# Layer 0's stacked queries loaded for eight heads at a time in place of four

## The chip, the cores and the metric

The kernel runs on all 8 cores of one Trainium2 chip. Each core has a matrix engine (PE, TensorE), a vector engine (DVE), a scalar engine (ACT), GpSimd (POOL), a queue engine (SP, SyncE) that here issues every transfer, and 16 DMA engines. All 8 cores run the same program on other rows, and nothing is exchanged between them. The metric is the device time of the slowest core in microseconds (us).

## What is computed

Two cross-attention blocks follow each other on x (2 x 1024 tokens, width 256, 16 heads of 16) with a context of 77 tokens per batch. Only the first part matters here:

```
# layer 0, attention (x: (2,1024,256); y: (2,77,192))
xn = layernorm(x); yn = layernorm(y)
q = (xn @ Wq) -> 16 heads of 16;   k, v = yn @ Wkv -> 16 heads of 16
attn = softmax(q k^T * 16**-0.5);  x = x + (attn v) @ Wproj + bproj
x = x + gelu(layernorm(x) @ W1 + b1) @ W2 + b2
# layer 1: self attention over the 1024 tokens, cross attention over the
# context, and an MLP of width 1024, each with its layernorm and residual
```

## The kernel before

Each core computes layer 0 for all 1024 tokens of its batch, in two chunks of 512 (`NC` = 2, `CH` = 512), and layer 1 for its own 256 tokens.

**Why queries are "stacked".** Scores are made with bf16 matmuls that must be as exact as fp32. So each query is split into three bf16 parts (`part1` to `part3`, made by ACT, DVE and POOL), and these are stored by SP to a scratch tensor in HBM, `q0_parts[j]` for chunk j (`sp_store`, L1068). Then `queries0(j, m)` reads them back into the tile `STK` in another arrangement: 112 partitions for each head, of which 96 come from one DMA that repeats the parts (L1078 in `sp_load_q`) and 16 from a second, smaller one (L1080). A group of `QUAD` = 4 heads takes one such pair of DMAs: 384 KB and 64 KB. `NQ` = 4 groups make up the 16 heads. `m` counts the two halves of the width, of eight heads each, since a store covers eight heads.

**Units.** The attention works through 8 units (4 groups in each of 2 chunks). Unit u is group u mod 4 of chunk u // 4. `pe_cross_step(pe, C, s)` writes out PE's order in step s: the scores that need row maxima (`scores`, L456) of unit s - 3, the scores from which the maxima are taken (`smax`, L470, two batches of 8 matmuls) of unit s, values (L481) of unit s - 4, and last the transpose (L506) of the maxima of unit s - 1. PE takes these strictly in this order. `smax` of a unit waits in its first batch for the semaphore of that group's pair of DMAs. DVE reduces each batch (L871), POOL splits the maxima (`nparts`), PE transposes them, DVE copies them to `nrow` (L900), and SP sends them into three more partitions of `STK` (`rows0(u)`, L1093), for which `scores` of unit u waits.

**SP's order.** SP issues its transfers one after another in the order in which they are written, and a wait holds back everything behind it:

```
context_keys(); sp_store(sp, (0, 1)); context_stack()
queries0(0, 0); queries0(0, 1)
sp_store(sp, (2, 3))
rows0(0); rows0(1)
queries0(1, 0)
rows0(2)
queries0(1, 1)
```

`sp_store(sp, (2, 3))` stores the parts of chunk 1 (6 DMAs of 128 KB), and `queries0(1, 0)` waits with `sp_stored(2)` until three of these have landed. Layer 1 uses the same helper with eight heads at a time (`queries1`), and `sp_load_k` (L1086 twice, 384 KB each, and L1088, 128 KB) for its keys, again eight heads at a time.

Of the kernel before, what the change touches and what calls it, by code (L numbers as in the profile page):

```python
# [19 lines left out]
NC = S // CH  # L20
TPC = CH // P
CT = D // P
# [4 lines left out]
NQ = HEADS // QUAD  # L27
# [37 lines left out]
def join(eng, st, names):  # L65

    for name in names.split():
        eng.wait_ge(st[name].sem, st[name].start + st[name].total)


def build(nc, x_d, ctx_d, w_d, wm_d, wc_d, cols_d, rows_d, out_d):
    es = ExitStack()
    with es:
        def sb(name, shape, dt):
            return es.enter_context(nc.sbuf_tensor(name, shape, dt))


        def scratch(name, n):
            return nc.dram_tensor(name, [HD, 3, HEADS, n], BF16, kind="Internal").ap()
        q0_parts = [scratch(f"q0_parts_{c}", CH) for c in range(NC)]  # L80
# [11 lines left out]
        STK = sb("STK", [P, NC, HEADS, CH], BF16)  # L92
# [75 lines left out]
        def stage(**totals):  # L168
            out = {}
            for name, total in totals.items():  # L170
                if name not in sems:
                    sems[name] = es.enter_context(nc.semaphore(name))
                    starts[name] = 0
                out[name] = Tally(sems[name], starts[name], total)
                starts[name] += total
            return out
# [68 lines left out]
        def cross(layer, units, n, lag):  # L245
            c = Cross(stage(smax=units * n // 2, maxed=units * n // 2, msplit=4 * units, t_ready=2 * units,
                            t_used=2 * units, mdma0=8 * units, mdma1=8 * units, st=units * n, exped=units * n,
                            pv=units, os=units, recd=units))
            c.layer, c.units, c.n, c.groups, c.exps, c.lag = layer, units, n, n // 2, n, lag
            c.steps = units + lag + 2  # L250

            c.turn = {}
            for s in range(c.steps):
                for what, u in (("out", s - lag - 2), ("rows", s - 1)):
                    if 0 <= u < units:
                        c.turn[what, u] = len(c.turn)
            return c

        stk = [[stage(**{f"stk{q}_{j}": 32}) for q in range(NQ)] for j in range(NC)]
        C0 = cross(0, NQ * NC, TPC, 3)  # L260
        kst = [[stage(**{f"stk{m}_{j}": 48}) for m in range(CT)] for j in range(NC)]
        qst = [[stage(**{f"qstk{m}_{j}": 32}) for m in range(CT)] for j in range(NC)]
# [176 lines left out]
        def q_stack(C, u, rows, i):  # L439

            return STK[0:rows, u // NQ, QUAD * (u % NQ) + i, :]

        def pe_cross_step(pe, C, s):
            n, u = C.n, s - C.lag
            per = C.exps // 2
            hpe = QUAD // C.exps

            def scores(e):
                if e == 0:

                    pe.wait_ge(*C[f"mdma{u % 2}"].at(16 * (u // 2 + 1)))
                k = C.exps * u + e

                pe.wait_ge(*C["exped"].at(k - 1))
                for i in range(hpe * e, hpe * e + hpe):
                    last = nc.tensor.matmul(PS[0:L, 4 + k % 2, (i % hpe) * n * P:(i % hpe + 1) * n * P],  # L456
                                            KSC[0:SKM, QUAD * (u % NQ) + i, :], q_stack(C, u, SKM, i),
                                            start=True, stop=True)
                last.then_inc(C["st"].sem, 1)

            def smax(g):
                q, k = s % NQ, C.groups * s + g
                if g == 0:

                    join(pe, stk[s // NQ][q], f"stk{q}_{s // NQ}")

                pe.wait_ge(*C["maxed"].at(k - 1))
                for j in range(8):
                    i, t = divmod(8 * g + j, n)
                    last = nc.tensor.matmul(PS[:, 2 * (k % 2) + j // 4, (j % 4) * P:(j % 4) * P + L],  # L470
                                            q_stack(C, s, SK, i)[:, t * P:(t + 1) * P],
                                            KSC[0:SK, QUAD * q + i, :], start=True, stop=True)
                last.then_inc(C["smax"].sem, 1)

            def values(v):
                pe.wait_ge(*C["exped"].at(C.exps * (v + 1)))

                pe.wait_ge(*C["os"].at(v))
                for i in range(QUAD):
                    k = C.exps * v + i // hpe  # L480
                    last = nc.tensor.matmul(PS[VW * i:VW * i + VW, 6, 0:n * P],  # L481
                                            VCP[:, 0, QUAD * (v % NQ) + i, :],
                                            PT[0:L, k % EXPS, (i % hpe) * n * P:(i % hpe + 1) * n * P],
                                            start=True, stop=True)
                last.then_inc(C["pv"].sem, 1)

            if 0 <= u < C.units:
                for e in range(per):
                    scores(e)
            if 0 <= s < C.units:  # L490
                smax(0)
            if 0 <= u - 2 < C.units:
                pe_out_transposes(pe, C, u - 2, n, C.turn["out", u - 2])
            if 0 <= u - 1 < C.units:
                values(u - 1)
            if 0 <= s < C.units:
                for g in range(1, C.groups):
                    smax(g)
            if 0 <= u < C.units:
                for e in range(per, C.exps):  # L500
                    scores(e)
            if 0 <= s - 1 < C.units:
                r = s - 1
                pe.wait_ge(*C["msplit"].at(4 * (r + 1)))
                pe.wait_ge(*C["t_used"].at(C.turn["rows", r]))
                nc.tensor.transpose(PS[0:12 * n, 7, 0:P // 2].bitcast(BF16), nparts[:, r % 2, 0:12 * n], identb[:]  # L506
                                    ).then_inc(C["t_ready"].sem, 1)

        def pe_out_transposes(pe, C, u, n, turn):
            pe.wait_ge(*C["os"].at(u + 1))  # L510
            pe.wait_ge(*C["t_used"].at(turn))
            for t in range(n):
                last = nc.tensor.transpose(PS[:, 7, t * P:(t + 1) * P], OS[:, t * P:(t + 1) * P], identf[:])
            last.then_inc(C["t_ready"].sem, 1)
# [556 lines left out]
        def sp_stored(sp, k):  # L1071
            sp.wait_ge(*it[f"stored{k % 4}"].at(48 * (k // 4 + 1)))

        def sp_load_q(sp, dst, src, sem, q, quads=1):

            heads = slice(QUAD * q, QUAD * (q + quads))
            part = src[:, :, heads, :].rearrange("d t (o h) n -> (d t) o (h n)", o=1)
            sp.dma_start(dst[0:6 * HD, heads, :].rearrange("p h n -> p (h n)"),  # L1078
                         part.to_broadcast([3 * HD, 2, part.shape[2]])).then_inc(sem, 16)
            sp.dma_start(dst[6 * HD:SK, heads, :], src[:, 0, heads, :]).then_inc(sem, 16)  # L1080
# [17 lines left out]
        def _(sp):  # L1098
# [22 lines left out]

            def queries0(j, m):
                sp_stored(sp, CT * j + m)
                for q in (2 * m, 2 * m + 1):
                    sp_load_q(sp, STK[:, j], q0_parts[j], stk[j][q][f"stk{q}_{j}"].sem, q)

            def rows0(u):
                j, q = divmod(u, NQ)
# [3 lines left out]
            sp_store(sp, (0, 1))  # L1132
            context_stack()
            queries0(0, 0)
            queries0(0, 1)
            sp_store(sp, (2, 3))
            rows0(0)
            rows0(1)
# [3 lines that stand above are left out]
# [613 lines left out]
```

## Time and profile before

| | us |
|---|---|
| median of 3 runs (lowest, highest) | 283.43 (282.23, 283.46) |
| the profiled execution's own time | 282.3 |
| its span on the slowest core (core 0) | 280.5 |
| spans of the other cores | 273.9 to 280.3 |
| PE busy | 242.4 (86%) |
| DVE, ACT, POOL busy | 153.0, 138.0, 111.0 |

The rest of this document speaks of the stretch from 28 to 60 us, in which layer 0's attention starts. The profile is of core 0 unless a core is named. A time in us is counted from the start of the core's span. A row of the timeline gives start, duration, engine and line, the tile written and read, the number of instructions merged in it, and in brackets how long the engine had been idle before and what ended that.

### The profile page before, as it was taken

To read this page: it belongs to the slowest core of one execution; us is meant where nothing else is said; L and a number is where in the kernel's file an instruction comes from. 1 tells how busy PE (TensorE), PEld (TensorE's weight loads), DVE (VectorE), ACT (ScalarE), POOL (GpSimd) and SP (SyncE) were. 2 spreads that over 40 slices of the span, in tenths; PEclk is the share of its full clock that TensorE was granted. 3 is DMA by queue.
4 is the path that set the end of the run, shared out by engine and by line. 5 is a ranking of instruction groups with operands and counts; after the bars stand their busy time and mean duration, and the time that the engine had idled before them with its cause. 6 is when DMAs were issued, how large, how long until landed. Compare 5 with 4: busy or idle time off the path is not lost.

```text
span 280.5 us, 4846 instructions; the slowest of 8 cores (273.9 to 280.5 us)
## 1 busy us (share of the span) xinstructions
PE 242.4 (86%) x1740; PEld 162.5 (58%) x1740; DVE 153.0 (55%) x307; ACT 138.0 (49%) x266; POOL 111.0 (40%) x180
## 2 busy tenths in 40 slices
PE   7688456989996999999996796999999888899895
PEld 5466332444655898988894253644444444766494
DVE  3285262354565557474626876467775356773532
ACT  1515304376691447446741324578878721353162
POOL 5129656347063069943021212251397843000300
PEclk9979955599996899999999997999999999999999
DMA  6974867425200000000384942535300000000001
GB/s 155 277 267 136 206 206 150 124 78 155 77 0 13 3 2 0 0 1 4 86 194 102 238 101 90 132 101 181 154 3 3 3 0 0 2 2 0 0 4 37
DMA packets 11059, 23.06 MB, mean 82 GB/s; under 512 B 2670, under 2 KB 7867, under 8 KB 10331
## 3 DMA queue, kind: packets, MB, share of 16 engines
q1 hardware_dynamic: 11035, 22.75, 30.2%
q8 instruction: 14, 0.23, 0.3%
q14 instruction: 10, 0.08, 0.1%
HBM read 18.58 MB, written 3.92 MB: 80 GB/s over the span
## 4 chain that ended last, share of the span: by engine, by line
PE 51%; DMA 17%; DVE 10%; SPq 6%; ACT 5%; issue 5%; POOL 3%; DVEq 0%; ACTq 0%; POOLq 0%
DMA VWT<-weights 6%; PE PS L357 6%; PE PS L565 5%; PE PS L358 5%; PE PS L359 5%; PE PS L539 4%; PE PS L524 3%; DMA PARTS<-weights_mlp 3%; PE PS L481 3%; PE PS L456 3%; DMA QS<-q_parts 3%; DVE XTL L797 2%; DMA q_parts<-PARTS 2%; PE PS L409 2%; PE PS L408 2%
## 5 line engine op out<-in xcount | busy, mean ns | idle before, releaser
L737 ACT ACTIVATE PTG<-PS 128x512 f32<-128x512 f32 x64 | 34.8, 597 | 6.1 <-PE PS L539 5.8
L942 DVE TENSOR_REDUCE nmax<-PS 128x2 f32<-128x1024 f32 x25 | 30.4, 1221 | 11.6 <-PE PS L524 11.6
L823 DVE TENSOR_TENSOR GHL<-PTG,GHL 128x512 fp32r<-128x512 f32 (+1 forms) x24 | 17.3, 720 | 26.5 <-ACT GHL L687 26.5
L357 PE MATMUL PS<-XTH,WH 128*128 128x512 f32 (+1 forms) x72 | 27.7, 384 | 3.2 <-DVE XTL L797 3.2
L994 POOL TENSOR_SCALAR var_eps<-mv 128x4 f32<-128x4 f32 (+1 forms) x8 | 2.2, 269 | 68.9 <-DVE mv L772 68.9
L358 PE MATMUL PS<-XTH,WL 128*128 128x512 f32 (+1 forms) x72 | 26.4, 366 | 0.0
L359 PE MATMUL PS<-XTL,WH 128*128 128x512 f32 (+1 forms) x72 | 26.3, 366 | 0.0
L524 PE MATMUL PS<-STK,QS 112*128 112x512 bf16 x64 | 23.4, 389 | 3.2 <-DVE X L831 1.5
L539 PE MATMUL PS<-QS,STK 115*128 115x256 bf16 x128 | 23.7, 278 | 2.2 <-DVE nmax L942 2.1
L704 ACT ACTIVATE PTG<-PS 77x512 f32<-77x512 f32 x32 | 17.3, 591 | 13.0 <-PE PS L456 12.8
L871 DVE TENSOR_REDUCE nmax<-PS 128x8 f32<-128x616 f32 x16 | 12.4, 797 | 18.3 <-PE PS L470 17.9
L565 PE MATMUL PS<-PTG,VWT 128*32 128x256 f32 x256 | 20.9, 398 | 1.7 <-ACT OS L694 1.3
L682 ACT ACTIVATE PTG<-PS,colv 128x512 f32<-128x512 f32 (+1 forms) x24 | 14.8, 616 | 14.8 <-PE PS L359 13.2
L1023 POOL TENSOR_TENSOR WL<-VWT,WH 128x512 fp32r<-128x512 f32 x15 | 20.7, 1381 | 1.2
L333 PE MATMUL PS<-KSC,identb 128*128 128x512 bf16 x84 | 20.6, 379 | 0.0
L408 PE MATMUL PS<-WH,GHL 128*128 128x256 f32 x80 | 20.5, 284 | 0.0
L409 PE MATMUL PS<-WL,GHL 128*128 128x256 f32 x80 | 20.2, 283 | 0.0
L1010 POOL TENSOR_TENSOR X<-X,rowv 128x256 f32<-128x256 f32 x22 | 17.4, 812 | 4.9 <-DVE XA L779 4.9
L687 ACT CAST GHL<-PTG 128x512 fp32r<-128x512 f32 (+1 forms) x24 | 13.2, 549 | 11.5 <-PE PS L412 10.9
L539 PEld LDWEIGHTS PS<-QS,STK 115*128 115x128 bf16 x128 | 10.6, 98 | 13.7 <-ACT PTG L737 4.0
L357 PEld LDWEIGHTS PS<-XTH,WH 128*128 128x128 f32 x72 | 14.1, 196 | 7.2 <-DVE XTL L797 4.6
L339 PE MATMUL PS<-identf 128*128 128x256 bf16 x108 | 15.8, 309 | 1.5 <-POOL identf L1585 1.5
(146 smaller groups left out, 529.8 us busy)
## 6 DMA issues: line engine op xcount, KB each, us to landing
STK<-q_parts SPq DMA_DIRECT2D x8, 384.0 KB, 5.1
STK<-k_parts SPq DMA_DIRECT2D x8, 384.0 KB, 5.2
VWT<-weights SPq DMA_DIRECT2D x4, 512.0 KB, 3.7
PARTS<-weights_mlp SPq DMA_DIRECT2D x1, 2048.0 KB, 8.2
VWT<-weights SPq DMA_DIRECT2D x1, 1792.0 KB, 16.5
q_parts<-PARTS SPq DMA_DIRECT2D x12, 128.0 KB
k_parts<-PARTS SPq DMA_DIRECT2D x12, 128.0 KB
QS<-q_parts SPq DMA_DIRECT2D x4, 384.0 KB, 7.5
```

The source lines that it names most:

```text
L333: nc.tensor.matmul(PS[:, 6, :], identb[:], KSC[:, :, :].rearrange("p h n -> p (h n)")[:, 0:512], start=True, stop=True)
L357: nc.tensor.matmul(out, lh, rh, start=(k == 0), stop=False)
L358: nc.tensor.matmul(out, ll, rh, start=False, stop=False)
L359: last = nc.tensor.matmul(out, lh, rl, start=False, stop=(k == n - 1))
L408: nc.tensor.matmul(PS[:, 4 + t, 0:D], gh, w2(WH, h), start=(h == 0), stop=False)
L409: nc.tensor.matmul(PS[:, 4 + t, 0:D], gh, w2(WL, h), start=False, stop=False)
L524: nc.tensor.matmul(PS[:, smax_bank(m), :], QS[0:SK, c, QUAD * q + i, t * P:(t + 1) * P], STK[0:SK, c, QUAD * q + i, :], start=True, stop=T ...
L539: last = nc.tensor.matmul(PS[:, st_bank(s, e), (i % 2) * OWN:(i % 2 + 1) * OWN], STK[0:SKM, c, QUAD * q + i, kt * P:(kt + 1) * P], QS[0:SK ...
L565: last = nc.tensor.matmul(PS[VW * i:VW * i + VW, 6, 0:OWN], VWT[:, KPC * cv + kv, QUAD * qv + i, :], PT[:, (2 * (s - 1) + i // 2) % EXPS, ...
L737: nc.scalar.activation(PT[:, k % EXPS, :], PS[:, st_bank(s, e), :], ACT.Exp, scale=SCALE).then_inc(C1["exped"].sem, 1)
L942: nc.vector.tensor_reduce(nmax1[:, c, q, j:j + 2], PS[:, smax_bank(m):smax_bank(m) + 2, :], AX.X, ALU.max, negate=True).then_inc(C1["maxed ...
L1023: nc.gpsimd.tensor_tensor(WL[:, out, :], raw, WH[:, out, :].bitcast(F32), ALU.subtract).then_inc(st["w_low"].sem, 1)
```

## The change

The pair of DMAs now covers eight heads in place of four, with one semaphore for each eight heads. So each `queries0` issues two DMAs (768 KB and 128 KB) in place of four (384, 64, 384 and 64 KB), and the first batch of `smax` of a unit waits for the eight heads that its group is half of. The order of everything else stays as it is.

```diff
-        stk = [[stage(**{f"stk{q}_{j}": 32}) for q in range(NQ)] for j in range(NC)]
+        stk = [[stage(**{f"stk{q}_{j}": 32}) for q in range(CT)] for j in range(NC)]
...
                 if g == 0:
 
-                    join(pe, stk[s // NQ][q], f"stk{q}_{s // NQ}")
+                    join(pe, stk[s // NQ][q // 2], f"stk{q // 2}_{s // NQ}")
...
             def queries0(j, m):
                 sp_stored(sp, CT * j + m)
-                for q in (2 * m, 2 * m + 1):
-                    sp_load_q(sp, STK[:, j], q0_parts[j], stk[j][q][f"stk{q}_{j}"].sem, q)
+                sp_load_q(sp, STK[:, j], q0_parts[j], stk[j][m][f"stk{m}_{j}"].sem, 2 * m, 2)
```

On SP, between the load of the context's keys and the rows of units 0 and 1, this is the order with the semaphores that are waited for (`stored0` and `stored1` are chunk 0's stores; a line stands for one DMA unless it has a count):

```order
-L1078 DMA STK<-q_parts 96x1x2048 [waits stored0]
-L1080 DMA STK<-q_parts 16x2048
-L1078 DMA STK<-q_parts 96x1x2048
-L1080 DMA STK<-q_parts 16x2048
-L1078 DMA STK<-q_parts 96x1x2048 [waits stored1]
-L1080 DMA STK<-q_parts 16x2048
-L1078 DMA STK<-q_parts 96x1x2048
-L1080 DMA STK<-q_parts 16x2048
+L1078 DMA STK<-q_parts 96x1x4096 [waits stored0]
+L1080 DMA STK<-q_parts 16x4096
+L1078 DMA STK<-q_parts 96x1x4096 [waits stored1]
+L1080 DMA STK<-q_parts 16x4096
```

Four DMAs stand where eight stood, with the same bytes in all, and what follows them on SP, chunk 1's stores, moves up by four places. The same happens at `queries0(1, 0)` and `queries0(1, 1)`, two places each.

On PE, in the steps of units 1 and 2, `stk0_0` is the semaphore of heads 0 to 3 before and of heads 0 to 7 after, and `stk1_0` that of heads 4 to 7 before and of heads 8 to 15 after:

```order
-L470 MATMUL PS<-KSC,STK 128x77 [waits maxed,stk1_0,res]
+L470 MATMUL PS<-KSC,STK 128x77 [waits maxed,stk0_0,res]
 L470 MATMUL PS<-KSC,STK 128x77 x7
 L470 MATMUL PS<-KSC,STK 128x77 [waits maxed]
 L470 MATMUL PS<-KSC,STK 128x77 x7
 L506 MATMUL PS<-identb,nparts 48x128 [waits t_used,msplit]
-L470 MATMUL PS<-KSC,STK 128x77 [waits maxed,stk2_0]
+L470 MATMUL PS<-KSC,STK 128x77 [waits maxed,stk1_0]
```

No matmul moves; what moves is what each unit's first batch waits for: unit 0 now also for heads 4 to 7, unit 2 also for heads 12 to 15, and units 4 and 6 likewise in chunk 1.

## Rows read from the trace of the kernel before

**Rows 1.** Page, part 4: what the chain that ended last is made of.

```profile
PE 51%; DMA 17%; DVE 10%; SPq 6%; ACT 5%; issue 5%; POOL 3%; DVEq 0%; ACTq 0%; POOLq 0%
```

**Rows 2.** Cores: span and mean granted clock of the three longest.

```profile
core 0: 280.5 us, clock 0.939
...
core 2: 280.0 us, clock 0.933
...
core 5: 280.3 us, clock 0.933
```

**Rows 3.** Chain that ended last, in order of time: start, us, what.

```profile
35.92 6.34 DMA q_parts<-PARTS
...
42.93 6.19 DMA STK<-q_parts
...
49.16 0.70 PE PS L470 x8
```

**Rows 4.** Timeline of SP's issues, core 0.

```profile
28.23 0.55 SPq L1078 DMA_DIRECT2D STK<-q_parts  x1
...
33.10 4.17 SPq L1068 DMA_DIRECT2D q_parts<-PARTS  x6
38.42 2.87 SPq L1093 DMA_DIRECT2D STK<-nrow  x2
42.27 0.61 SPq L1078 DMA_DIRECT2D STK<-q_parts  x1
...
185.47 1.20 SPq L1086 DMA_DIRECT2D STK<-k_parts  x2
```

**Rows 5.** Timeline of PE, core 0.

```profile
34.61 0.96 PE L470 MATMUL PS<-KSC,STK 112*128 112x77 bf16 x16 [4.12 <-DMA STK<-q_parts]
...
38.07 1.22 PE L470 MATMUL PS<-KSC,STK 112*128 112x77 bf16 x16
...
46.15 1.05 PE L456 MATMUL PS<-STK,KSC 115*77 115x512 bf16 x2
49.16 0.70 PE L470 MATMUL PS<-KSC,STK 112*128 112x77 bf16 x8 [1.97 <-DMA STK<-q_parts]
...
54.40 0.73 PE L470 MATMUL PS<-KSC,STK 112*128 112x77 bf16 x8
...
58.80 0.45 PE L470 MATMUL PS<-KSC,STK 112*128 112x77 bf16 x8
```

**Rows 6.** DMA issues (KB, us to landing), core 0, issued 30.05, 32.47, 44.21, 186.71.

```profile
STK<-q_parts SPq DMA_DIRECT2D x1, 64.0 KB, 5.8
...
STK<-q_parts SPq DMA_DIRECT2D x1, 64.0 KB, 6.6
...
STK<-q_parts SPq DMA_DIRECT2D x1, 64.0 KB, 5.9
...
STK<-k_parts SPq DMA_DIRECT2D x1, 128.0 KB, 5.4
```

**Rows 7.** Windows, core 0: last three columns are PEclk, DMA share, GB/s.

```profile
32.00:38.00 6.00, 2.44 (x33) 1.97 (x33) 2.75 (x4) 0.62 (x1) 2.91 (x6) 0.74 0.94 255
...
44.00:49.00 5.00, 3.08 (x20) 1.33 (x17) 1.72 (x3) 2.74 (x6) 2.92 (x7) 0.50 0.92 193
```

**Rows 8.** Core 2: timelines of SP and PE.

```profile
40.96 2.66 SPq L1093 DMA_DIRECT2D STK<-nrow  x2
44.39 0.61 SPq L1078 DMA_DIRECT2D STK<-q_parts  x1
...
49.44 0.70 PE L470 MATMUL PS<-KSC,STK 112*128 112x77 bf16 x8 [0.44 <-DMA STK<-q_parts]
```

**Rows 9.** DMA issues, core 2, issued 47.56 (us to landing).

```profile
STK<-q_parts SPq DMA_DIRECT2D x1, 64.0 KB, 4.2
```

**Rows 10.** Core 5: timeline of PE, and its DMA issued 43.35.

```profile
47.63 0.70 PE L470 MATMUL PS<-KSC,STK 112*128 112x77 bf16 x8 [1.33 <-DMA STK<-q_parts]
...
STK<-q_parts SPq DMA_DIRECT2D x1, 64.0 KB, 5.6
```

## The prediction

> **What bounds the kernel now.** I read four views, in this order. First the page's chain: half of it is PE and the rest changes hands among all the engines [rows 1], so no engine is the bound everywhere, and what matters is which wait ends last at the place of the change. Second the cores: three are within 0.5 us of the longest, cores 0, 5 and 2 [rows 2], so a time for this change has to be worked out on all three. Third the chain in order of time near 30 to 50 us: it goes through the stores of chunk 1's queries (6.34 us from the issue to the landing), then through the first load of chunk 1 (6.19 us after its second DMA was issued), and arrives at PE at 49.16 [rows 3]. From there on it is carried by computing engines, with waits that each follow from the step before, so I take a shift at 49 us to reach the end one for one. That is the place of the change: the first `smax` of unit 4 (chunk 1).
>
> Fourth the timelines of SP and PE, to see how much of these waits is spare. PE idles 1.97 us before 49.16, for the load; the matmuls before it end at 46.15 + 1.05 = 47.20 [rows 5]. Core 2 idles 0.44 us there [rows 8], core 5 1.33 us [rows 10]. So this load is late on all three, and if it came at once, PE would win at most these 1.97, 0.44 and 1.33 us. The same load before unit 0 ends PE's wait of 4.12 us at 34.61 [rows 5].
>
> **What the change removes.** Eight of 16 DMA issues on SP. One costs about 0.6 us of SP (0.61 at 42.27, and six in 4.17 at 33.10 [rows 4]). Four of them stand ahead of the stores at 33.10, so these start 2.4 us earlier. The chain seems to say that this is worth 2.4 us. I think it is worth almost nothing, for two reasons:
> 1. The stores' bytes flow behind the loads' bytes. From 32 to 38 us the DMA engines are busy 94% of the time, at 255 GB/s [rows 7]: the loads of chunk 0 (16 heads, 4 x 448 KB) still stand ahead when the stores are issued. Merging does not take away a byte, so the stores land perhaps 1 us earlier and not 2.4.
> 2. Between the stores and `queries0(1, 0)` SP issues the rows of units 0 and 1, which wait for PE, DVE and POOL. They end at 38.42 + 2.87 = 41.29, and the load is issued at 42.27 [rows 4]. So the most that can be won at this issue is 42.27 - 41.33 = 0.94 us, and only if the rows are not later themselves.
>
> On the first point the Trainium skill ("DMA: Bandwidth & Descriptors", section "Queues, rings and completion order") says that each DMA engine takes its descriptors in the order of its ring; by that rule, the trace agrees, as stores issued at 33 to 37 us land at 42.26 behind a full queue.
>
> **What it adds.** Three waits now end with the landing of eight heads.
>
> *Unit 0.* The first load is issued at 28.23 [rows 4]. Both groups (four DMAs) have landed at 30.05 + 5.8 = 35.85 [rows 6], 7.6 us later, while PE starts on the first group alone at 34.61 [rows 5]. How long two DMAs with the same 896 KB take, no row shows. The nearest row is layer 1's load of keys: 896 KB in three DMAs of eight heads, first issue at 185.47 [rows 4], landed at 186.71 + 5.4 = 192.1 [rows 6], so 6.65 us, with nothing beside it. From below I take that less one issue (6.05), from above the present four-DMA time (7.6 here). I take about 0.7 less than the present time: the bytes and their engines are the same, and 1.2 us of issues go, of which part was hidden behind the engines' work. So 28.23 + 6.9 = 35.1, and PE starts at 35.3: **0.7 us later** (bounds: 0 and 1.4).
>
> *Unit 2.* Its `smax` starts at 38.07 [rows 5]. It now also needs heads 12 to 15, which today land at 32.47 + 6.6 = 39.1 [rows 6]. Less 0.7 this is 38.4, below 38.07 + 0.7 = 38.8, so it adds nothing of its own; without the 0.7 it would hold PE to 39.1, 1.0 us later than now. This counts because the transpose of unit 1's maxima stands behind it in PE's order, and SP's rows of unit 1 wait for that, and `queries0(1, 0)` stands behind these rows. Either way the rows now end at 41.29 + 0.7 to 1.0 = 42.1. So the 0.94 us that could be won at this issue are nearly used up: the load is issued at about 42.15 in place of 42.27.
>
> *Unit 4, which decides.* Today the first group's load frees PE at 49.16, and the second group's lands at 44.21 + 5.9 = 50.1 [rows 6], 7.85 us after 42.27. The DMA engines are 92% busy in this stretch at 193 GB/s [rows 7], so this time too is mostly bytes. With 0.7 off: 42.15 + 7.15 = 49.3, PE at 49.4, **+0.2 us on core 0**. The other cores lose more, as their first group is not as late. Core 2: the rows end at 40.96 + 2.66 = 43.62 and the load is issued at 44.39 [rows 8]; 0.8 us later for the rows gives 44.4, no gain. Its second group lands at 47.56 + 4.2 = 51.8 [rows 9]; less 0.7 this is 51.1 against 49.44: **+1.7 us**. Core 5: the second group lands at 43.35 + 5.6 = 48.95; less 0.7 it is 48.25, PE at 48.3 against 47.63 [rows 10]: **+0.7 us**.
>
> *Units 5 and 6.* Unit 5 then has its heads already. The load for units 6 and 7 is issued after 47 us and has until 58.80 [rows 5], where unit 6's `smax` stands; 7 to 8 us of loading fit, with over 3 us spare. If that cover were gone it would cost what it lacks, but the timeline gives no sign of it.
>
> **The sum.** Core 0 280.5 + 0.2 = 280.7; core 5 280.3 + 0.7 = 281.0; core 2 280.0 + 1.7 = 281.7. The slowest core goes from 280.5 to 281.7, **+1.2 us**. The profiled execution took 282.3 with a span of 280.5, so it would take 283.5; its own time is 1.1 us under the median of 283.43, and the shift put on the median gives **284.6 us**. That is 0.42% more. A measurement of this kernel can tell about 0.5% (1.4 us) from no change, so the likeliest case lies just inside "no change".
>
> A rule that speaks against my sum: the Trainium skill ("DMA: Bandwidth & Descriptors", section "Anatomy of one DMA") fits a DMA's time as a fixed 2.0 us plus its bytes at 436 GB/s. By it, as an estimate, 896 KB would take 4.1 us, PE would no longer wait for the load, and the change would win what the next rival gives at most. The 6.65 us of the keys say that the load is slower than that here.
>
> **The rivals.**
>
> *A. The chain means what it says: faster.* If the loads are limited by their issues and not by their bytes, two DMAs take about 6.05 us. Then unit 0 is not late (28.23 + 6.05 = 34.3), the rows end at 41.29 as now, the load is issued at 41.33 and lands at 47.4, against 49.16 now: -1.7 us on core 0, -1.3 at most on core 5. Core 2 would have 43.66 + 6.05 = 49.7, which is no gain. The time would be 283.4 with core 2 as it is, and down to 281.7 if it fares like core 0. It wins from the point at which eight heads take less than 49.1 - 41.3 = 7.8 us on core 0, but less than 5.7 us on core 2. For it speaks the idle SP chain; against it the 94% and 92% busy DMA engines. Chance 0.20, of which 0.12 beyond 0.5%.
>
> *B. It is hidden, or the cores' shifts cancel: no change.* The issue saved and the second group's lateness balance within 0.4 us on the cores that end last. Time 283.4. Chance 0.15.
>
> *C. PE's clock makes it dearer: slower.* The same eight matmuls take 0.73 us at 54.40 and 0.45 at 58.80 [rows 5]: PE runs at the lower of its two levels (1.2 GHz; 0.50 granted in 44 to 49 us [rows 7]) and is at 2.4 GHz only after a long busy stretch. A unit's step takes 54.40 - 49.16 = 5.2 us at the low level and 58.80 - 54.40 = 4.4 across the rise. If a later start of unit 4 keeps one more unit at the low level, that costs at least 5.2 - 4.4 = 0.8 us, and up to twice that, on top of 1.2: 285.4 to 286.2. Against it: the rise may as well move only with the work. Chance 0.20.
>
> My forecast, a later unit 4 at a cost of 0.5 to 1.9 us, has 0.45; its own range is 283.9 to 285.3, and 0.18 of it lies beyond 1.4 us, as core 2's 1.7 shows.
>
> **How the numbers follow.** Faster: 0.12 from A. Slower: 0.20 from C and 0.18 from the forecast, with 0.02 for more than one of them together, so 0.40. The rest, 0.48, is no change. The range leaves out the deeper half of A and what lies above C: 282.7 to 286.2.
>
> **What the profile after would show.** Right: two loads of 768 and 128 KB, the second landing 6.5 to 7.3 us after the first's issue; PE's first L470 at about 35.3; SP's stores from about 30.7; the rows of units 0 and 1 ending at about 42.1; the next load at once behind them, with no wait for the stores; unit 4's L470 at 49.4 on core 0 after an idle time of over 1.5 us, and 0.7 to 1.7 us later than now on the others. Wrong: a load of 896 KB that lands in 6.0 us or less, or unit 4 before 48.5 on core 0 (A); the 0.73 us form of L470 for one more unit (C). The prediction would be wrong by most if the stores or the loads were held up by something that these rows do not show, such as slower reads by the larger DMA.

## The result, and the profile after

The changed kernel takes 287.6 us in the median (285.69 to 287.75, 4 runs), the kernel before 283.3 us in the runs beside it: a ratio of 1.0121 with a 95% interval of 1.0073 to 1.0169, so about 3.4 us slower (the interval covers 2.1 to 4.8 us; the two medians lie 4.3 us apart). In some executions the cores of one half of the chip, or of both, run at a lower granted clock and take longer; all ratios here are of executions without that. The forecast was 284.6 us, with a range of 282.7 to 286.2, and it gave 0.48 to a change too small to be told and 0.40 to slower. The direction and the wait at unit 4 were right, the size was about a third of what came. The profiled execution took 285.69 us.

Of the cores, these are the two that are read below (span, mean granted clock):

```profile
core 0: 282.3 us, clock 0.949
...
core 2: 283.9 us, clock 0.926
```

SP's timeline on core 0, against [rows 4] (start, us):

```profile
28.52 0.55 SPq L1078 DMA_DIRECT2D STK<-q_parts  x1
...
30.97 4.13 SPq L1068 DMA_DIRECT2D q_parts<-PARTS  x6
41.24 2.94 SPq L1093 DMA_DIRECT2D STK<-nrow  x2
44.22 0.61 SPq L1078 DMA_DIRECT2D STK<-q_parts  x1
```

The stores of chunk 1 are issued 2.1 us sooner (30.97, before 33.10), as four issues ahead of them are gone. But SP's rows of units 0 and 1 end at 44.18, before 41.29, and chunk 1's load follows at once at 44.22, before 42.27.

PE's timeline on core 0, against [rows 5]:

```profile
37.19 1.20 PE L470 MATMUL PS<-KSC,STK 112*128 112x77 bf16 x16 [6.41 <-DMA STK<-q_parts]
...
40.96 1.22 PE L470 MATMUL PS<-KSC,STK 112*128 112x77 bf16 x16
...
46.86 1.04 PE L456 MATMUL PS<-STK,KSC 115*77 115x512 bf16 x2
52.24 0.70 PE L470 MATMUL PS<-KSC,STK 112*128 112x77 bf16 x8 [4.33 <-DMA STK<-q_parts]
...
57.48 0.73 PE L470 MATMUL PS<-KSC,STK 112*128 112x77 bf16 x8
...
62.01 0.45 PE L470 MATMUL PS<-KSC,STK 112*128 112x77 bf16 x8
```

Unit 0 starts 2.6 us later (37.19 for 34.61), unit 2 2.9 us later (40.96 for 38.07), unit 4 3.1 us later (52.24 for 49.16), and the wait ahead of unit 4 is 4.33 us in place of 1.97. Unit 6, in the last row, starts 9.8 us after unit 4 (9.6 before) and waits for nothing: on all eight cores its heads have landed 5.0 us or more before it starts.

Core 0's DMA issues of 29.12, 30.34 and 44.88 (KB, us to landing), against [rows 6]:

```profile
STK<-q_parts SPq DMA_DIRECT2D x1, 128.0 KB, 7.8
...
STK<-q_parts SPq DMA_DIRECT2D x1, 128.0 KB, 10.6
...
STK<-q_parts SPq DMA_DIRECT2D x1, 128.0 KB, 7.3
```

So heads 0 to 7 land at 36.9, 8.4 us after their first issue, and not after the 6.9 that I had put down. Heads 8 to 15 land at 40.9, just before unit 2 starts (40.96); its row shows no idle time, as PE is busy with the transpose of unit 0 until then. Unit 4's heads land at 52.2, 8.0 us after the issue at 44.22. This is core 0 from the issue of chunk 1's load to the landing of heads 4 to 7, before and after (the last three columns are granted clock, DMA share and GB/s):

```profile
42.27:50.12 7.85, 5.20 (x35) 2.71 (x39) 1.87 (x4) 3.23 (x6) 4.73 (x9) 0.50 0.74 163
```

```profile
44.22:52.20 7.98, 3.57 (x22) 1.62 (x20) 1.72 (x3) 3.24 (x6) 5.32 (x12) 0.50 0.80 190
```

The DMA engines are about as busy in both, 74% and 80%. The 92% of [rows 7] is from a window that starts 1.7 us behind the issue.

The chain of the slowest core, core 2, goes through the stores and the load of chunk 1, as core 0's did before in [rows 3]:

```profile
34.48 1.71 POOL PARTS L1003 x2
36.19 8.56 DMA q_parts<-PARTS
...
45.44 6.23 DMA STK<-q_parts
51.67 0.05 issue
51.71 0.70 PE PS L470 x8
```

The same stretch of core 2 in the kernel before:

```profile
37.58 6.80 DMA q_parts<-PARTS
...
45.05 4.35 DMA STK<-q_parts
49.40 0.05 issue
49.44 0.70 PE PS L470 x8
```

The last of the stores that are waited for is issued at 36.19 in place of 37.58. It does not gain the whole of the saved issues, as it now waits for POOL to make that part, and what it gains is lost again: it lands at 44.75 in place of 44.38. So the issues saved buy nothing for this core.

One core of one execution says little, so I worked out the same steps on all eight cores from their timelines, and later took a second profile of each kernel. Means over the cores, in us; "landed" is the last of the transfers named (of the stores, the three that are waited for):

```
                                   before    before    after     after
                                   (1st)     (2nd)     (1st)     (2nd)
first load's issue to unit 0        5.7       5.5       7.9       7.8
same issue to heads 0-7 landed      7.8       7.3       7.7       7.6
same issue to heads 8-15 landed    10.8      10.6      11.5      11.4
same issue to chunk 1 stores landed 14.0     13.8      14.3      14.3
same issue to chunk 1 load's issue 14.0      13.8      14.9      14.8
chunk 1 load's issue to unit 4      5.5       5.4       7.5       7.7
same issue to its heads 0-7 landed  7.1       6.9       7.4       7.6
PE at 1.2 GHz from about 34 us on  20.1      21.8      25.6      24.7
unit 4 to the first L326           20.1      20.6      20.8      20.8
first load's issue to first L326   39.6      39.9      43.2      43.3
```

L326 is the transpose that follows unit 7's maxima. By then the changed kernel is 3.5 us behind, counted from the first load's issue, which is about the whole difference in time. The parts: 0.9 to 1.0 from the later issue of chunk 1's load, 2.0 to 2.2 from its longer wait, and 0.2 to 0.7 from the stretch between unit 4 and L326.

### The profile page after: what moved, and what is told of

Its sections match the earlier page's. It is cut to its first block, busy times and chain, and to the rows that moved or that the text cites. A ratio compares the mean times of both kernels' runs of the same rounds, so it can differ in the third digit from the quotient of the medians.

```text
span 283.9 us, 4838 instructions; the slowest of 8 cores (279.3 to 283.9 us)
## 1 busy us (share of the span) xinstructions
PE 245.8 (87%) x1740; PEld 164.6 (58%) x1740; DVE 154.7 (54%) x307; ACT 138.2 (49%) x266; POOL 110.5 (39%) x180
## 4 chain that ended last, share of the span: by engine, by line
PE 62%; DVE 11%; DMA 11%; ACT 6%; issue 5%; POOL 3%; SPq 1%; DVEq 0%; ACTq 0%; POOLq 0%
PE PS L357 7%; PE PS L359 6%; PE PS L358 6%; PE PS L565 5%; PE PS L539 4%; DMA PARTS<-weights_mlp 3%; PE PS L524 3%; DVE XTL L797 3%; PE PS L481 3%; PE PS L456 3%; DMA q_parts<-PARTS 3%; PE PS L349 3%; PE PS L409 3%; PE PS L408 3%; PE PS L412 3%
## 5 line engine op out<-in xcount | busy, mean ns | idle before, releaser
L357 PE MATMUL PS<-XTH,WH 128*128 128x512 f32 (+1 forms) x72 | 27.1, 376 | 3.1 <-DVE XTL L797 3.1
L333 PE MATMUL PS<-KSC,identb 128*128 128x512 bf16 x84 | 20.6, 379 | 0.0
L687 ACT CAST GHL<-PTG 128x512 fp32r<-128x512 f32 (+1 forms) x24 | 13.2, 549 | 11.5 <-PE PS L412 10.9
L339 PE MATMUL PS<-identf 128*128 128x256 bf16 x108 | 16.5, 320 | 1.5 <-POOL identf L1584 1.5
L357 PEld LDWEIGHTS PS<-XTH,WH 128*128 128x128 f32 x72 | 13.9, 193 | 6.6 <-DVE XTL L797 3.4
```

The costliest lines, as they stand in the source:

```text
L333: nc.tensor.matmul(PS[:, 6, :], identb[:], KSC[:, :, :].rearrange("p h n -> p (h n)")[:, 0:512], start=True, stop=True)
L357: nc.tensor.matmul(out, lh, rh, start=(k == 0), stop=False)
```

## The experiments

Each ratio is to the kernel before, run beside it, with its 95% interval. Means over the cores are of one profile each.

**The waits alone (e1).** Loads as before, waits as in the change:

```diff
-                    join(pe, stk[s // NQ][q], f"stk{q}_{s // NQ}")
+                    for h in (q, q + 1 - q % 2):
+                        join(pe, stk[s // NQ][h], f"stk{h}_{s // NQ}")
```

> The loads stay as they were (four heads a pair of DMAs, 16 issues), and only PE's wait changes: each unit's first batch waits for both groups of its eight heads. If the waits alone make the change slow (theory W), this costs as much as the change, +3 to +4.5 us against the kernel before, and unit 4's first L470 on core 0 stands at 50 to 52 us. If the larger DMAs themselves are slow (theory D: 8 KB rows take longer for the same bytes), this costs under half of it, +0.5 to +1.5 us, with unit 4 within 1.5 us of the kernel before.

Ratio 1.0147 (1.0094 to 1.0199). The profile that is read comes from a second series of executions of the same kernel:

> The kernel of the first experiment once more, for its profile: loads as before, waits for eight heads. If the waits alone are the cause, the mean over the cores is as in the changed kernel: unit 0 starts 7.5 to 8.2 us after the first load's issue (5.7 before), unit 4 7.0 to 7.8 us after its load's issue (5.5 before), and the time is 3.5 to 4.5 us over the kernel before.

Ratio 1.0099 (1.0044 to 1.0153), about 2.8 us, less than the 3.5 to 4.5 expected. Core 0's timeline of SP and of PE (L1079 and L471 are L1078 and L470 here):

```profile
28.81 0.55 SPq L1079 DMA_DIRECT2D STK<-q_parts  x1
...
43.02 0.61 SPq L1079 DMA_DIRECT2D STK<-q_parts  x1
```

```profile
36.06 1.20 PE L471 MATMUL PS<-KSC,STK 112*128 112x77 bf16 x16 [5.20 <-DMA STK<-q_parts]
...
50.40 0.68 PE L471 MATMUL PS<-KSC,STK 112*128 112x77 bf16 x8 [3.60 <-issue]
```

Means over the cores: unit 0 8.0 us after the first issue, chunk 1's load at 14.9, unit 4 7.5 after it. These are the changed kernel's 7.9, 14.9 and 7.5 to 0.1 us. So with 16 DMAs or with 8, of 4 KB rows or of 8 KB rows, PE's waits end at the same time, and no gain from the issues saved shows. Theory D, slow large DMAs, is left with a part that costs PE nothing here: heads 8 to 15 land at 10.8 us in this kernel and at 11.5 in the changed one, the stores of chunk 1 at 13.9 and at 14.3, while unit 2 starts at 11.65 us in both and the rows of unit 1 end at 14.9 in both. Within these intervals the waits are the whole cost. Part of it comes by way of the clock: from unit 4 to L326 this kernel needs 21.9 us (before 20.1 and 20.6), and PE is at 1.2 GHz for 27.7 us.

**Chunk 0 alone (e2), and chunk 1 alone (e3).** Merged loads and their waits in one chunk only (`merged` lists the pairs of chunk and half):

```diff
+        merged = [(0, 0), (0, 1)]      # the other kernel: [(1, 0), (1, 1)]
...
+                if (j, m) in merged:
+                    sp_load_q(sp, STK[:, j], q0_parts[j], stk[j][2 * m][f"stk{2 * m}_{j}"].sem, 2 * m, 2)
+                    return
```

> Eight heads a load for chunk 0 alone, chunk 1 as before. My prediction saw the cost in unit 4's wait for chunk 1's load, and the later start of unit 0 as nearly covered: by that +0 to +0.7 us here. The rival: the later rows of units 0 and 1 push the issue of chunk 1's first load (44.22 after, 42.27 before on core 0) and PE's clock stays low for longer, +1.5 to +2.5 us.

Ratio 1.0029 (0.9990 to 1.0067). Unit 0 is as late as in the change (8.1 us), the load of chunk 1 is issued at 15.1, but unit 4 follows 5.6 us later as before: 1.1 us at unit 4. The time shows about 0.8, which cannot be told from nothing.

> Eight heads a load for chunk 1 alone, chunk 0 as before. By my prediction's reading nearly all of the cost is here: +1 to +2.5 us, unit 0 at 34 to 35 us and the load of chunk 1 issued at 42.3 as before, unit 4 at 49.5 to 51. By the rival (the start of chunk 0 decides) under +1 us. If the two halves of the change add up, e2 and e3 together give the +4 us of the whole.

Ratio 1.0124 (1.0064 to 1.0183), so about 3.5 us. Chunk 0 is as before (5.7 and 13.8 us), unit 4 comes 7.4 us after its load's issue. That is more than the 1 to 2.5 us expected. Core 0's PE (L473 is L470):

```profile
34.17 1.20 PE L473 MATMUL PS<-KSC,STK 112*128 112x77 bf16 x16 [3.18 <-DMA STK<-q_parts]
...
50.20 0.70 PE L473 MATMUL PS<-KSC,STK 112*128 112x77 bf16 x8 [2.92 <-DMA STK<-q_parts]
```

The place of the forecast, unit 4's wait, is confirmed. But counted from the first load's issue unit 4 is only 1.7 us later in the mean; another 1.0 to 1.5 us come between unit 4 and L326 (21.6 us, before 20.1 and 20.6). Unit 6 waits for its heads on no core. The two halves add up to 1.5%, against 1.2% for the whole with its interval to 1.7%.

**The second halves alone (e4).** `merged = [(0, 1), (1, 1)]`:

> Heads 0 to 7 of each chunk in two loads as before, heads 8 to 15 in one: half of the issues are saved and no unit that PE is starved for (0 and 4) waits for more. Theory W: within 0.5 us of the kernel before, or up to 0.5 faster through the issues saved. Theory D: up to 1 us slower, since the stores of chunk 1 flow behind a slower load of heads 8 to 15.

Ratio 1.0024 (0.9995 to 1.0052), not told from nothing. Units 0 and 4 wait as before (5.5 and 4.9 us), while chunk 1's load goes out at 14.7 in place of 14.0. Two things hold it: PE now idles 2.0 us in the mean before unit 2, for heads 12 to 15 (0.2 before), so that the rows of unit 1 end at 14.7 in place of 13.1, and the stores land at 14.6 in place of 14.0. Either alone would have moved the issue by 0.6 to 0.7 us, and the issues saved ahead of both do not make up for it.

**Unit 4's wait alone (e10).** Nothing else of the change:

```diff
+                    if s == NQ:
+                        join(pe, stk[1][1], "stk1_1")
```

> The kernel before with one wait added: unit 4's first batch also waits for heads 4 to 7 of chunk 1. Loads and issues stay. If this one wait is most of the cost, as e3 says, unit 4 starts 7.1 to 7.6 us after the issue of its load (5.5 before) and the time is 2.5 to 3.5 us over the kernel before (ratio 1.009 to 1.012). If e3's cost was in the larger DMAs or in units 6 and 7, it is under 1 us.

Ratio 1.0046 (1.0015 to 1.0078), about 1.3 us. Core 0 (L472 is L470; its load was issued at 41.31):

```profile
38.05 1.22 PE L472 MATMUL PS<-KSC,STK 112*128 112x77 bf16 x16
...
47.85 0.68 PE L472 MATMUL PS<-KSC,STK 112*128 112x77 bf16 x8 [1.74 <-issue]
50.33 0.70 PE L472 MATMUL PS<-KSC,STK 112*128 112x77 bf16 x8
53.07 0.73 PE L472 MATMUL PS<-KSC,STK 112*128 112x77 bf16 x8
```

The one join makes unit 4 1.2 us later in the mean (6.7 us after its load's issue), less than I expected, as its second group landed 6.6 us after the issue here and 7.4 in e1 and in e3. It slows the kernel, clear of noise, but its interval and e3's meet only at their ends (1.0064 to 1.0078). From unit 4 to L326 this kernel's profile shows 21.9 us, as in e1. Why chunk 1's heads 4 to 7 land 0.7 us sooner here than in e3 stays open, and with it whether the larger DMAs add to e3's cost.

**The clock (e5 and e6).** The forecast had a rival in which PE stays at its lower clock for longer. It does: 25.6 us in place of 20.1 in the mean (24.7 and 21.8 in the second pair of profiles). To see what that costs, PE's idle time was filled with matmuls of no use, in the changed kernel and in the kernel before (28, 10 and 5 in place of 48, 4 and 14):

```diff
+                    if s == 4:
+                        pe_warm(14)
...
+                if s == 0:
+                    pe_warm_bank(48, 0)
+                if s == 3:
+                    pe_warm(4)
                 pe_cross_step(pe, C0, s)
```

> The changed kernel with matmuls of no use put into PE's idle time: 48 of 256 columns ahead of unit 0, 4 of 512 ahead of unit 0's scores, 14 of 512 ahead of unit 4's first batch. No wait is shorter. If a part of the cost is the clock (mean over the cores of the stretch at 1.2 GHz: 20.1 us before, 25.6 after; unit 4 to the end of it 7.0 and 9.0 us), this shortens the low stretch and takes back 1 to 3 of the 4 us. If the cost is the waits alone, the time stays within 0.7 us of the changed kernel, or gets worse where the matmuls run into the wait's end.

> The kernel before with the same filling, sized to its shorter idle times (28, 10 and 5). If the low clock from 34 to 55 us costs time in the kernel before too, this is 1 to 4 us faster than it; if the clock does not follow, it is the same or up to 1 us slower.

Ratio 1.0017 (0.9967 to 1.0068) for the changed kernel with the filling, and 0.9874 (0.9820 to 0.9927) for the kernel before with it. Windows of core 0 from 34 to 62 us, first the changed kernel, then with the filling, then the kernel before with the filling (the last three columns are granted clock, DMA share and GB/s):

```profile
34.00:62.00 28.00, 17.83 (x135) 9.38 (x136) 10.63 (x19) 7.85 (x15) 12.46 (x32) 0.57 0.54 131
```

```profile
34.00:62.00 28.00, 22.00 (x201) 11.15 (x201) 12.75 (x24) 10.75 (x20) 14.43 (x37) 0.94 0.59 145
```

```profile
34.00:62.00 28.00, 22.09 (x197) 11.09 (x196) 13.00 (x25) 11.40 (x21) 15.09 (x39) 0.88 0.59 162
```

The clock follows: 0.57 becomes 0.94, and the stretch at the low clock shrinks to 5.6 and 6.0 us in the mean. From unit 4 to the first L326 both kernels then need 17.6 and 17.5 us, where they needed 20.8 and 20.1. So the low clock costs either kernel about 3 us. But it is not needed for the difference: with the clock kept up in both, the changed kernel is 3.7 us behind at L326 (40.6 and 36.9), as it was without (3.5). Rival C's mechanism is there, as a small part of this change's cost: 0.2 to 0.7 us between unit 4 and L326, which the filling takes away. In e1, e3 and e10 that part is larger (21.6 to 21.9 us, one profile each).

**The order within a pair (e7).** The kernel before with the 64 KB DMA issued ahead of the 384 KB one:

```diff
+            sp.dma_start(dst[6 * HD:SK, heads, :], src[:, 0, heads, :]).then_inc(sem, 16)
             sp.dma_start(dst[0:6 * HD, heads, :].rearrange("p h n -> p (h n)"),
                          part.to_broadcast([3 * HD, 2, part.shape[2]])).then_inc(sem, 16)
-            sp.dma_start(dst[6 * HD:SK, heads, :], src[:, 0, heads, :]).then_inc(sem, 16)
```

> The kernel before with the 64 KB DMA of each pair issued ahead of the 384 KB one. In the kernel before, the small one lands 1.2 to 1.9 us after the large one, and PE waits for both. If it is late because it is issued last and flows behind the large one, units 0 and 4 start 0.5 to 1 us earlier and the time falls by 0.3 to 1 us. If the last bytes of a pair land when they land, whatever their order (the theory by which the changed kernel saves nothing), the time is the same within 0.5 us.

Ratio 0.9971 (0.9937 to 1.0005). On core 0 the first pair, issued at 29.45 (the large one) and 29.08, lands so, and below it the first pair of the kernel before:

```profile
STK<-q_parts SPq DMA_DIRECT2D x1, 384.0 KB, 5.0
STK<-q_parts SPq DMA_DIRECT2D x1, 64.0 KB, 2.1
```

```profile
STK<-q_parts SPq DMA_DIRECT2D x1, 384.0 KB, 4.5
STK<-q_parts SPq DMA_DIRECT2D x1, 64.0 KB, 5.5
```

The small DMA lands 2.1 us after its issue where it is first, and 5.5 where it is second (2.7 and 4.9 in the mean of the cores). Unit 4 starts 4.95 us after its load's issue, before 5.5, and unit 0 0.3 us sooner than in the first profile of the kernel before (but as in its second). The time goes the same way, but 0.3% cannot be told from nothing.

**Which of the two holds chunk 1's load (e9).** The changed kernel with `queries0(1, 0)` ahead of `rows0(1)`:

```diff
-            rows0(1)
             queries0(1, 0)
+            rows0(1)
```

> The changed kernel with chunk 1's first load issued ahead of the rows of unit 1. In the changed kernel it is issued 14.9 us after chunk 0's first load, right behind these rows, while the stores have landed 0 to 1.7 us sooner. If the rows hold it up (my prediction's point 2), the issue moves 0.5 to 1 us forward and the time falls by 0.3 to 1 us against the changed kernel. If the stores hold it up, nothing moves.

Ratio 1.0155 (1.0105 to 1.0205), against 1.0121 of the change; the intervals overlap. SP's timeline on core 0:

```profile
40.07 0.82 SPq L1093 DMA_DIRECT2D STK<-nrow  x1
42.59 0.62 SPq L1078 DMA_DIRECT2D STK<-q_parts  x1
43.26 0.59 SPq L1080 DMA_DIRECT2D STK<-q_parts  x1
43.89 2.75 SPq L1093 DMA_DIRECT2D STK<-nrow  x2
```

The load is issued 14.9 us after the first one in the mean, as in the change: in this execution it waited for the stores, which landed at 14.9. So it was not won forward, and the rows of unit 1, now behind it, came later and put unit 4 at 8.6 us after the issue. In the changed kernel itself the stores land at 14.3 and the rows end at 14.9, so 0.6 us were to be won. Here the stores came 0.6 us later (14.9), and heads 0 to 7 landed later too (8.1 us, there 7.7); why is not shown. What the run does show is that my point 2 was half of the truth: rows and stores lie so close together that taking one away leaves the other.

**A version that beats both (e8).** The filling of e6 and the order of e7 together, in the kernel before:

> Candidate for a better version: the kernel before with PE's idle time filled (as in e6, ratio 0.987) and the small DMA of each pair first (as in e7, ratio 0.997; units 0 and 4 started 0.3 and 0.5 us sooner after their load's issue). If both hold and add up, 4 to 5 us faster than the kernel before (ratio 0.983 to 0.987). If the small DMA's place does nothing, it is as e6; if the fill, sized to the old idle times, now runs into the wait's end, it is up to 0.5 us slower than e6.

Ratio 0.9866 (0.9828 to 0.9904): 280.34 us in the median of 6 runs, 284.17 beside it. That is the best version here, though not told apart from e6; the order within the pair adds nothing that shows (unit 4 at 5.5 us after its issue).

**How far one profile can be trusted (e11 and e12).**

> The kernel before, unchanged, for a second profile on another chip. It shows how far the means over the cores move between executions. [...]

> The changed kernel, for a second profile on the same chip. The waits as in its first profile, within 0.3 us on the mean (7.9, 14.9 and 7.5 us). The low clock stretch was 25.6 us on the mean; in the experiment with the waits alone it was 27.7. If the clock adds to the cost, it is again over 24 us here.

The profiled executions took 283.70 and 286.67 us. The second columns of the table above are theirs: PE's waits and the issue of chunk 1's load repeat within 0.25 us, the landings within 0.55 us, and the low clock within 1.7 us in the mean. What the change moved (2.2 to 2.3, 0.9 to 1.0 and 2.0 to 2.2 us) is well over that, so it is its doing. The part behind unit 4 is 0.7 us by the first pair of profiles and 0.2 by the second.

## Why the prediction was wrong

*What held*: unit 4's wait for chunk 1's heads 4 to 7 decides, the issues saved on SP gain nothing, the load of chunk 1 goes out right behind the rows (on core 2 right behind the stores, 0.03 us later), and unit 6 has its heads in time. e1 and e3 show the first two.

*The step that failed is the size of the unit 4 term*, the later start of unit 4, forecast as +0.2, +1.7 and +0.7 us on cores 0, 2 and 5. Counted from the first load's issue it is 2.8, 2.5 and 3.3 us on these cores, and 2.9 and 3.2 in the means of the two pairs of profiles. It has two parts, and both were too small:

1. *The wait for the load*, measured 2.0 to 2.2 us longer.
   - The discount of 0.7 us for two DMAs in place of four was wrong. Heads 0 to 7 of chunk 0 land 7.7 and 7.6 us after the first issue, before 7.8 and 7.3; those of chunk 1 7.4 and 7.6, before 7.1 and 6.9. Nothing is saved. The load of keys (6.65 us), from which I took part of it, was issued when the DMA engines had little else to do (14% busy ahead of it, 54% during it, as the rows below the list show).
   - I read today's wait from single cores of one execution. On core 0 the first group of chunk 1 happened to free PE 6.9 us after its issue, while the mean of the eight cores was 5.5, and in the second profile core 0 had 5.35. So on this core the new wait looked cheap. All eight cores of the same trace gave a gap of 1.6 us between the two groups' landings, and that, without the discount, is within 0.4 to 0.6 us of what came.
2. *The issue of chunk 1's load*, forecast 0.1 us sooner, measured 0.9 to 1.0 later. This is unit 0 passed on: forecast 0.7 us later, measured 2.2 and 2.3, for the same two reasons. The rows of unit 1 then end at 14.9 us after the first load's issue, before 13.1. The 0.9 us by which the stores used to land behind these rows cover half of that.

The load of keys, core 0 before, during it and ahead of it (the last three columns are granted clock, DMA share and GB/s):

```profile
185.40:192.10 6.70, 6.70 (x67) 2.99 (x59) 4.65 (x6) 5.31 (x12) 0.80 (x4) 1.00 0.54 140
180.00:185.40 5.40, 5.36 (x48) 2.87 (x50) 3.11 (x5) 3.88 (x9) 3.41 (x7) 1.00 0.14 26
```

Put into the sum, core 2 without the discount has +2.4 us, which is 282.4 and +1.9 for the slowest core, and with the 0.9 to 1.0 of the issue 2.8 to 2.9. The rest is the stretch behind unit 4 (0.2 to 0.7), which the forecast took as passing the shift on one for one.

*Unit 2*: forecast to add nothing of its own, and so it is, but not for the reason given. Heads 8 to 15 land 0.8 us later than before (11.5 and 11.4 for 10.8 and 10.6) and not 0.7 sooner. Unit 0 is late enough to cover that: unit 2 starts at 11.65 us here, and at 11.65 in e1, where these heads land at 10.8. Only where unit 0 is on time, in e4, does PE idle for them.

*The stores*, which I had 1 us sooner, land 0.3 to 0.5 us later although issued about 2.3 us sooner in the mean. The Trainium skill ("DMA: Bandwidth & Descriptors", section "Queues, rings and completion order") says that each DMA engine takes its descriptors in the order of its ring. By that rule the stores' bytes start behind those of the loads issued before them, and the trace agrees: heads 8 to 15 land 0.8 us later, and the stores behind them are late too. Why the larger loads end later is not shown.

*Rival A* (faster by the chain) fell with the change itself and with e4: with the issues saved, no load and no store landed sooner by more than 0.2 us, and most landed later. The Trainium skill ("DMA: Bandwidth & Descriptors", section "Anatomy of one DMA") gives the fixed cost of 2.0 us plus bytes at 436 GB/s as a fit for DMAs that GpSimd issues, while SP issues these. The estimate of 4.1 us for 896 KB that the prediction made from it stands against 7.4 to 7.7 here, so it does not carry over to these loads.

*Rival C* (the clock), with a chance of 0.20, was there in the trace: PE is at 1.2 GHz for 5.5 us longer in the first pair of profiles and 3.0 in the second. The time of 287.6 us lies above its 286.2, but e5 against e6 shows that the clock is not the main part of the difference.

## What to carry to other kernels

When a load is made larger so that fewer are issued, compare when its first user starts now with when the last byte of the larger load lands now, and put nothing down for issues saved that no row shows to be worth time: here eight issues less gave nothing, with the DMA engines 92 and 94% busy in the two windows of [rows 7]. Do this for every wait that the change touches, as a late start passes on to the next load's issue. Take the difference as a mean over all cores and not from the core that ended last, which can be late at this very place, as core 0 was. And try to fill a wait that cannot be shortened, where PE's clock falls in it: that was worth 1.3% here, about as much as the change cost.

## What the runs showed of the hardware

- 896 KB of queries took 7.4 to 7.7 us from the first issue to the last landing in two DMAs, and 6.9 to 7.8 in four (means over the cores, two profiles each).
- With larger DMAs the second 896 KB landed 0.8 us later (11.5 and 11.4 us after the first issue, in place of 10.8 and 10.6).
- A 64 KB DMA issued 0.6 us behind one of 384 KB landed 5.5 us after its issue, and 2.1 us after it where it was issued first (core 0; 4.9 and 2.7 in the mean).
- PE at 1.2 GHz for 20 to 26 us around the waits cost each kernel about 3 us between unit 4 and L326 (20.8 and 20.1 us, and 17.6 and 17.5 with the idle time filled).
